# Time mixing with 64x64 output products, a two-copy state, head pairs over two banks and another order of products

**Profile.** The page is one execution under the profiler, slowest core; times in us unless marked ns, Lnnn a source line. Parts: engine busy times, 40 slices in busy tenths (PEclk is TensorE's granted clock), DMA queues, the critical chain, the costliest instruction groups (busy, mean ns, idle before and its releaser), DMA issues. The chain is left out here.

```text
span 1550.7 us, 33368 instructions
## 1 busy us (share of the span) xinstructions
PE 1300.7 (84%) x12579; PEld 1160.3 (75%) x12579; DVE 1035.3 (67%) x2978; ACT 639.1 (41%) x1770; POOL 746.9 (48%) x1036
## 2 busy tenths in 40 slices
PE   3589999999998578878888888727999999999996
PEld 1467777777777357767777767517999999999996
DVE  3678888888888356676676666434666667667664
ACT  0034444444444234434444444214445545555452
POOL 0044444444444244445555545354565665665652
PEclk9599999999999589999999999857999999999998
DMA  7120000000000300000100000012334334333322
GB/s 150 32 79 2 2 3 2 2 3 2 3 3 2 86 4 18 21 18 21 22 14 22 21 18 22 18 39 65 70 79 97 75 76 99 76 80 83 66 44 25
DMA packets 77340, 60.59 MB, mean 39 GB/s; under 512 B 37338, under 2 KB 71678, under 8 KB 77182
## 3 DMA queue, kind: packets, MB, share of 16 engines
q1 hardware_dynamic: 57214, 37.33, 9.3%
q0 software_dynamic: 19968, 21.14, 8.3%
HBM read 38.44 MB, written 19.99 MB: 38 GB/s over the span
## 5 line engine op out<-in xcount | busy, mean ns | idle before, releaser
L1849 ACT ACTIVATE d_hid<-bank,expert_b 128x246 f32<-128x246 f32 x320 | 131.7, 463 | 215.8 <-PE bank L1880 211.4
L1718 POOL DMA_INDIRECT out<-d_res,d_who x80 | 130.0, 1625 | 159.0 <-DVE d_res L1806 133.9
L1880 PE MATMUL bank<-d_xg_upper,d_w_upper 128*128 128x246 f32 x640 | 180.6, 282 | 8.7 <-DVE d_xg_lower L1769 5.2
L1778 DVE TENSOR_TENSOR d_hid_lower<-d_hid,d_hid_upper 128x492 fp32r<-128x492 f32 x160 | 103.4, 674 | 126.4 <-ACT d_hid_upper L1841 126.4
L1898 PE MATMUL bank<-d_w_upper,d_hid_upper 128*123 128x256 f32 x640 | 183.0, 286 | 0.0
L1880 PE MATMUL bank<-d_xg_lower,d_w_upper 128*128 128x246 f32 x640 | 180.2, 282 | 0.0
L1898 PE MATMUL bank<-d_w_lower,d_hid_upper 128*123 128x256 f32 x640 | 179.9, 281 | 0.0
L1880 PE MATMUL bank<-d_xg_upper,d_w_lower 128*128 128x246 f32 x640 | 179.9, 281 | 0.0
L1898 PE MATMUL bank<-d_w_upper,d_hid_lower 128*123 128x256 f32 x640 | 179.3, 280 | 0.0
L582 POOL TENSOR_TENSOR a_xf<-a_xf,a_hT 128x256 f32<-128x256 f32 x128 | 86.5, 697 | 118.3 <-DVE a_xf L643 118.3
L599 POOL TENSOR_TENSOR a_kq<-a_kq,a_tot 128x128 f32<-128x128 f32 x192 | 89.1, 476 | 94.9 <-PE bank L841 94.3
(11 more groups left out here) (293 smaller groups left out, 3452.3 us busy)
## 6 DMA issues: line engine op xcount, KB each, us to landing
expert_w<-in_L_ffn_W SPq DMA_DIRECT2D x16, 1024.0 KB, 5.3
x_stream<-in_L_attn_query SPq DMA_DIRECT2D x64, 64.0 KB, 2.2
out<-b_x SPq DMA_DIRECT2D x64, 64.0 KB, 2.7
normed<-y_stream SPq DMA_DIRECT2D x64, 64.0 KB, 2.0
wmod<-in_L_wmod SPq DMA_DIRECT2D x2, 1536.0 KB, 8.0
d_who<-lists,get POOLq DMA_INDIRECT x80, 2.4
d_rows<-normed,d_who POOLq DMA_INDIRECT x80, 2.7
out<-d_res,d_who POOLq DMA_INDIRECT x80
```

Source lines behind the costliest of these rows:

```text
L1718: pool.indirect_dma_start(out=out[:, :], out_offset=bass.IndirectOffsetOnAxis(ap=token(n, i), axis=0), in_=res[n % 2][:, i, :], in_offset= ...
L1778: dve.tensor_tensor(hs[slot % 2][1][:, fs, :], hid[:, fs, :], hs[slot % 2][0][:, fs, :], ALU.subtract).then_inc(HD[f"lower{j}"], 1)
L1849: act.activation(hid[:, f, :], m.bank[1 + j][:, (f % 2) * GROUP:(f % 2 + 1) * GROUP], ACT.Gelu_apprx_tanh, bias=m.b1[s][:, f:f + 1]).then_ ...
L1880: last = pe.matmul(m.bank[1 + f // 2][:, (f % 2) * GROUP:(f % 2 + 1) * GROUP], w1[w][:, k, f * P:(f + 1) * P], xg[slot % 2][x][:, k * GROU ...
```

**Starting point.**

| | before |
|---|---|
| median of 3 runs | 1554.15 us (1551.38 to 1554.81) |
| profiled execution, its own time | 1552.52 us |
| its span in the profile | 1550.7 us |
| TensorE matmul, share of the span | 1300.7 us, 84% |
| VectorE | 1035.3 us, 67% |
| ScalarE | 639.1 us, 41% |
| GpSimd | 746.9 us, 48% |
| granted TensorE clock, mean | 0.937 |

**Task.**

```python
h = _layernorm(x) * (1 + ca) + sa          # ca, sa: one vector for each batch entry
xx = shift(h) - h
xxx = h + xx * time_maa_x
m = tanh(xxx @ time_maa_w1); m = einsum('btfl,flc->fbtc', m, time_maa_w2)   # mw mk mv mr
xw, xk, xv, xr = [h + xx * (time_maa_i + m_i) for i in "wkvr"]
r, k, v = xr @ W_r, xk @ W_k, xv @ W_v      # 4 heads of 64 channels
w = exp(-exp(time_decay + tanh(xw @ time_decay_w1) @ time_decay_w2))
for t in range(T):                          # S: 64 x 64 for each batch entry and head
    kv = k[t][:, None] * v[t][None, :]
    y[t] = r[t] @ (S + u[:, None] * kv)
    S = w[t][:, None] * S + kv
x = x + ga * (norm_by_head(y) @ W_o)
...
```

**Modification.**

- Output: keys, attention and state are no longer spread into padded tiles. Keys times values, attention times values and queries times state are products of 64x64 blocks, one for each batch entry and head. The state has two copies that alternate, and its layout is batch entry first.
- The product with the old state is a chain of its own (`leave`), one tile behind `output`, so there is one more round at the end.
- PSUM banks are held in pairs: the two heads of a pair lie at the same place of two banks, and one VectorE instruction covers both (mask copies, diagonal, state). Output, keys times values and transposed keys share one pair.
- Norm: VectorE subtracts the mean and multiplies by the inverse deviation in one instruction; scale and shift of the modulation are applied by ScalarE when it reads the transposed tile, in four instructions of 64 columns.
- The steps of all chains have new numbers, and so the order of the products in a round is another.

The diff, cut to its core:

```diff
-    m.bank = [ctx.enter_context(nc.psum_tensor(f"bank{i}", [P, 512], FP32)) for i in range(8)]
+    m.pair = [ctx.enter_context(nc.psum_tensor(f"banks{i}", [P, 2, 512], FP32)) for i in range(4)]
+    m.bank = [m.pair[i // 2][:, i % 2, :] for i in range(8)]
...
-        att = slots("a_att", [P, KH, 2, STEPS])
-        blk = sb("a_blk", [P, HEADS, P])
-        kt = sb("a_kt", [P, BATCH, CH])
-        state = sb("a_state", [P, BATCH * KH, HEAD])
-        sdec = sb("a_sdec", [P, BATCH * KH, HEAD])
-        sblk = sb("a_sblk", [P, BATCH * KH, P])
+        att = slots("a_att", [P, 2, KH * STEPS])
+        kt = sb("a_kt", [P, CH])
+        state = [sb(f"a_state{s}", [P, BATCH, KH, HEAD]) for s in range(2)]
+        sdec = sb("a_sdec", [P, BATCH, KH, HEAD])
...
-                dve.scalar_tensor_tensor(xm[:, :], x, mv[:, 0:1], m.mod[0][:, 1, :], ALU.subtract, ALU.mult)\
-                   .then_inc(ND["xm"], 1)
-                yield 1
+                yield 2
                 dve.wait_ge(*NP("rstd", t))
-                dve.wait_ge(*ND("xm", t))
-                dve.scalar_tensor_tensor(h[:, :], xm[:, :], rstd[:, 0:1], m.mod[0][:, 0, :], ALU.mult, ALU.add)\
-                   .then_inc(ND["h"], 1)
-                yield 9
+                dve.tensor_scalar(xhat[:, :], x, mv[:, 0:1], rstd[:, 0:1], ALU.subtract, ALU.mult)\
+                   .then_inc(ND["xhat"], 1)
+                yield 7
...
-                    for j, step in enumerate(((5, 8, 12), (3, 6, 10))[c]):
+                    for j, step in enumerate((1, 4, 8)):
...
-                            for q in range(2):
-                                dve.tensor_tensor(att[slot][:, :, q, :], by_head(lbank[0][q], P), m.dmask[:, :, :],
-                                                  ALU.mult).then_inc(LD[c][f"diag{q}"], 1)
-                            dve.wait_ge(*LD[c]("diag1", t))
+                            dve.tensor_tensor(att[slot][:, :, :], lbank[0][:, :, P:2 * P],
+                                              m.dmask[:, :, :].rearrange("p (q k) s -> p q (k s)", q=2), ALU.mult)\
+                               .then_inc(LD[c]["diag"], 1)
+                            dve.wait_ge(*LD[c]("diag", t))
                             dve.sem_inc(passed["dve"], 1)
                         if i != 4:
-                            for q in range(2):
-                                dve.copy_predicated(att[slot][:, :, q, :], m.lmask[:, i, :, :], by_head(lbank[c][q]))\
-                                   .then_inc(LD[c][f"cp{i}{'ab'[q]}"], 1)
+                            dve.copy_predicated(att[slot][:, :, :],
+                                                m.lmask[:, i, :, :].rearrange("p (q k) s -> p q (k s)", q=2),
+                                                lbank[c][:, :, 0:P]).then_inc(LD[c][f"cp{i}"], 1)
...
             def output(t, slot, turn):
 
-                yield 2
+                yield 5
                 dve.wait_ge(*LD[1]("tot5", t))
-                if begun(t, 1):
+                if t:
                     dve.wait_ge(*YD("state", t - 1))
-                dve.tensor_tensor(sdec[:, :, :], state[:, :, :],
-                                  tots[slot][6][:, :].rearrange("p (n one) -> p n one", one=1)
-                                  .to_broadcast([P, KH * BATCH, HEAD]), ALU.mult).then_inc(YD["sdec"], 1)
-                yield 11
+                dve.tensor_tensor(
+                    sdec[:, :, :, :], state[(t - 1) % 2][:, :, :, :],
+                    tots[slot][6][:, :].rearrange("p (k b one) -> p b k one", b=BATCH, one=1)
+                    .to_broadcast([P, BATCH, KH, HEAD]), ALU.mult).then_inc(YD["sdec"], 1)
                 dve.wait_ge(*YE("kv", t))
                 dve.wait_ge(*YD("sdec", t))
-                dve.wait_ge(*YA("sblk1", t))
-                dve.tensor_tensor(state[:, :, :], sdec[:, :, :],
-                                  kvbank[:, CH:2 * CH].rearrange("p (n j) -> p n j", j=HEAD), ALU.add)\
+                if t:
+                    dve.wait_ge(*YA("y", t - 1))
+                dve.tensor_tensor(state[t % 2][:, :, :, :], sdec[:, :, :, :],
+                                  obank[:, :, KV:KV + P].rearrange("p b (k j) -> p b k j", j=HEAD), ALU.add)\
                    .then_inc(YD["state"], 1)
...
-                act.activation(hT[slot][:, :, :, 1:STEPS + 1],
-                               hbank[:, 0:CH].rearrange("p (k b s) -> p k b s", k=KH, b=BATCH), ACT.Copy)\
-                   .then_inc(NA["hT"], 1)
-                yield 8
+                for k in range(KH):
+                    for b in range(BATCH):
+                        n = k * P + b * STEPS
+                        last = act.activation(hT[slot][:, k, b, 1:STEPS + 1], hbank[:, n:n + STEPS], ACT.Identity,
+                                              bias=m.cm[:, 2, k, b:b + 1], scale=m.cm[:, 3, k, b:b + 1])
+                last.then_inc(NA["hT"], 1)
+                yield 7
...
             def output(t, slot, turn):
+                yield 2
+                act.wait_ge(*YE("kT", t))
+                act.activation(kt[:, :], obank[:, 0, KT:KT + CH], ACT.Copy).then_inc(YA["kt"], 1)
+
+            def leave(t, slot, turn):
                 yield 0
-                act.wait_ge(*LD[1]("cp5b", t))
-                for b in range(BATCH):
-                    act.activation(blk[:, :, b * STEPS:(b + 1) * STEPS],
-                                   att[slot][:, :, :, :].rearrange("p k q s -> p (k q) s"), ACT.Copy,
-                                   scale=m.side[:, b:b + 1]).then_inc(YA[f"blk{b}"], 1)
-                yield 1
-                act.wait_ge(*YE("kT", t))
-                for b in range(BATCH):
-                    rows = slice(b * STEPS, (b + 1) * STEPS)
-                    act.activation(kt[rows, b, :], kvbank[rows, 0:CH], ACT.Copy).then_inc(YA[f"kt{b}"], 1)
-                yield 2
-                if begun(t, 1):
-                    act.wait_ge(*YD("state", t - 1))
-                for q in range(2):
-                    act.activation(sblk[:, :, q * HEAD:(q + 1) * HEAD], state[:, :, :], ACT.Copy,
-                                   scale=m.side[:, q:q + 1]).then_inc(YA[f"sblk{q}"], 1)
-                yield 5
                 act.wait_ge(*YE("y", t))
-                act.activation(at(m.y, t), ybank[:, 0:CH], ACT.Copy).then_inc(YA["y"], 1)
+                act.activation(at(m.y, t).rearrange("p (k q j) -> p q k j", k=KH, q=2),
+                               obank[:, :, 0:P].rearrange("p q (k j) -> p q k j", k=KH), ACT.Copy)\
+                   .then_inc(YA["y"], 1)
 
             act.wait_ge(ready, 1)
-            unrolled_pipeline([(output, 4), (mix, 1), (norm, 0)], TILES, S)
+            unrolled_pipeline([(leave, 5), (output, 4), (mix, 1), (norm, 0)], TILES, S)
...
-                yield 9
-                pe.wait_ge(*ND("h", t))
+                yield 3
+                pe.wait_ge(*ND("xhat", t))
                 if begun(t, 1):
-                    pe.wait_ge(*FA("dt", t - 1))
-                for k in range(KH):
-                    last = pe.transpose(hbank[:, k * P:(k + 1) * P], h[:, k * P:(k + 1) * P], m.ident[:, :])
+                    pe.wait_ge(*NA("mt", t - 1))
+                for k in range(KH):
+                    last = pe.transpose(hbank[:, k * P:(k + 1) * P], xhat[:, k * P:(k + 1) * P], m.ident[:, :])
                 last.then_inc(NE["hT"], 1)
-                yield 16
+                yield 14
...
-                        yield 5
+                        yield 7
...
-                yield 6
+                yield 8
                 pe.wait_ge(*FP("add0", t))
-                if begun(t, 1):
-                    pe.wait_ge(*NA("mt", t))
+                if followed(t):
+                    pe.wait_ge(*NA("hT", t + 1))
...
-                yield 13
+                yield 12
                 pe.wait_ge(*FA("dt", t))
-                if followed(t):
-                    pe.wait_ge(*NA("hT", t + 1))
                 for k in range(KH):
                     last = pe.matmul(hbank[:, k * P:(k + 1) * P], m.dw2[:, k * P:(k + 1) * P], dt_[:, :],
                                      start=True, stop=True)
                 last.then_inc(FE["w"], 1)
-                yield 15
+                yield 13
...
-                    for j, step in enumerate(((3, 10, 14), (0, 4, 12))[c]):
+                    for j, step in enumerate((0, 5, 9)):
...
+            def tokens(b):
+                return slice(b * STEPS, (b + 1) * STEPS)
+
+            def channels(q):
+                return slice(q * HEAD, (q + 1) * HEAD)
+
             def output(t, slot, turn):
+                yield 4
+
+                pe.wait_ge(*LP[1]("kq5", t))
+                if t:
+                    pe.wait_ge(*YA("y", t - 1))
+                for k in range(KH):
+                    last = pe.transpose(obank[:, 0, KT + k * P:KT + (k + 1) * P], kq[slot][:, k, :], m.ident[:, :])
+                last.then_inc(YE["kT"], 1)
+                yield 6
```

(133 more changed lines are left out.)

3 lines of the change are left out of this document (removed).

**Predicted.** TensorE was taken to bound the time mixing rounds: 1.1 us less brings the period to about 12.2 us, 32 tiles save about 37 us, 1 to 2 us come back: 1554 - 36 = 1518 us, between 1490 and 1542 us.

**Effect.** New time over old: 1.0058, so slower.

| | before | after |
|---|---|---|
| median of 10 runs, same comparison | 1553.36 us (1551.38 to 1559.02) | 1564.30 us (1559.60 to 1569.94) |
| ratio, 95% interval | 1 | 1.0058 (1.0042 to 1.0074) |
| profiled execution, its own time | 1552.52 us | 1559.60 us |
| its span in the profile | 1550.7 us | 1557.8 us |
| TensorE matmul, busy | 1300.7 us | 1270.7 us |

What follows compares the result with a forecast made beforehand.

Steps and rivals of the forecast that it cites:

- The size of the cut: TensorE's output chain: wide products of 2.49 us replaced by three groups of 64x64 products, 1.38 us together; 1.1 us less per round.
- All of it lies on the engine that sets the period: Time mixing rounds: the 1.1 us cut lies wholly on TensorE, busy 147.72 of 160 us and taken to set the period.
- the idle time of 1.0 us: TensorE in one round: idle time assumed about as before, 1.0 us, and called the uncertain part.
- VectorE sheds work too: VectorE in the rounds: one norm instruction for two and one mask copy for two, so it should not become the limit.
- The slower way that was named: New order: products behind four ScalarE norm instructions wait 1.15 us, receptance product 0.5 us; round 0.55 us longer, 1572 us.
- Smaller terms: Extra round at the end and a few small products in the preparation: give back 1 to 2 us.

**Why the prediction was wrong.**

The prediction was 1518 us, by 1.1 us less TensorE time in each of 32 rounds with the idle time of TensorE taken as 1.0 us, as before. The kernel takes 1564.30 us where it took 1553.36 us, a ratio of 1.0058 (1.0042 to 1.0074). A steady round of the time mixing lasts 13.52 us where it lasted 13.37 us.

- **The size of the cut was right.** Between 300 and 460 us TensorE was busy for 147.72 of 160 us before and 133.23 us after. Times the rounds of 13.37 and 13.52 us, that is 12.34 us and 11.26 us in a round: 1.08 us less, where 1.1 us was forecast.
- **The step that failed is "All of it lies on the engine that sets the period", and with it the idle time of 1.0 us, for which no wait was worked out.** TensorE was busy for 92% of the time, and the prediction took that for the limit. When attention times values (1.10 us in a round) was left out of the kernel before, with everything else as it was, the round fell by 0.34 us only, from 13.37 to 13.03 us, and TensorE's idle time rose from 1.06 to 1.84 us. So TensorE's load set the period by 0.34 us; behind that stood a path through VectorE and GpSimd. The Trainium skill, in "Perfetto Trace Analysis", section "Identifying the Most-Contended Engine", warns that the matmul busy share is no good measure of nearness to the roofline, and for TensorE has the busy share of its weight loads used, beside its arithmetic rate. The weight loads were busy for 125.49 of 160 us before, less than VectorE's 133.43 us, and in the runs it was indeed an order with less of VectorE's work on the path that shortened the round.
- **The main cause of the measured outcome is the order of the instructions.** In the changed kernel a round is a closed chain: first product of levels 3 to 5, 0.53 us to VectorE, 7.55 us of VectorE with hardly a pause to GpSimd's addition, 0.84 us to the receptance product (xr with W_r), 4.60 us of TensorE to the next such first product, 13.52 us together. All three groups of output products stand in TensorE's round off this chain, so their cut became idle time (2.29 us, where 1.0 us was forecast). With the norm's instruction on VectorE moved in front of the levels the round was 13.08 us; with the state moved behind the last two mixes as well, and attention times values behind the receptance and key products, it was 12.56 us and the kernel took 1529.98 us, 0.9847 (0.9814 to 0.9880) of the kernel before. No operation differs between those kernels and the changed one.
- **"VectorE sheds work too" was nearly nothing.** Its busy time in a round went from 133.43 / 160 x 13.37 = 11.15 us to 130.16 / 160 x 13.52 = 11.00 us. A mask copy of 256 columns takes 434 ns, where two of 128 columns filled about 2 x 245 ns (64.7 us for 264); and the two instructions that prepare the shift mix went from 349 to 709 ns each, as told below.
- **The slower way that was named was half right.** It had a wait of products behind the norm's four ScalarE reads, and a wait of the receptance product. The wait of keys times values for ScalarE came, 0.81 us, but with the copy of the keys put ahead of the reads it went and the round fell by 0.11 us only. What counted was the wait of the receptance product for VectorE and GpSimd: it was 0.39 us, and it grew to 1.13 us when the other wait went, since the chain runs through it.
- **Smaller terms.** 1 to 2 us were put down for preparation and the extra round. The time mixing starts 2.90 us later: the eight small products that the norm's scale and shift add to the preparation lengthened a group of TensorE from 3.58 to 6.98 us, and VectorE's wait for the first part of the input went from 3.31 to 4.30 us; no run tested these apart. The end of the stage, from the last receptance product, is 4.62 us shorter in spite of the extra round. And three rounds of the profiled execution lasted 14.67 us, with TensorE's clock at half for a while; that is 3.5 of the 9.24 us that the rounds lost.

Two things stay open. One is the size of each part in the 0.15 us by which the steady round grew: the two orders have different chains, and no run put the new products alone into the old order. One part can be read, though its cause was not tested: the addition of GpSimd for which the receptance product waits in the changed kernel took 0.79 us, where the one in the old order took 0.68 us.

```profile
310.48 0.79 POOL L579 TENSOR_TENSOR a_xf<-a_xf,a_hT 128x256 f32<-128x256 f32 x1 [2.03 <-DVE a_xf L637]
...
303.53 0.68 POOL L582 TENSOR_TENSOR a_xf<-a_xf,a_hT 128x256 f32<-128x256 f32 x1 [1.68 <-DVE a_xf L643]
```

The other is what the profile does not cover: the two profiled executions differ by 7.08 us, the medians by 10.94 us. The profiled execution of the changed kernel is the fastest of its ten, 1559.60 us at a mean granted clock of 0.936, and the slowest took 1569.94 us at 0.926; whether the rest of the 10.94 us is more rounds at half the clock was not read, since one execution only has a trace.

**What to carry to other kernels.**

An engine that is busy 92% of a pipelined round may set its period by a small margin only (here 0.34 of 13.37 us). Before a cut is counted, follow one round backwards from an instruction to the same instruction of the round before, across engines, and see whether the chain runs through what is cut; a piece that stands beside a long unbroken run of another engine turns into waiting. When work is rearranged, look on the busiest following engine for instructions whose result nobody on the chain needs yet, and put them behind those that are needed, or into its pauses.

**What the hardware showed that was not expected.**

The two instructions on VectorE that prepare the shift mix read two tiles in SBUF. Rows of the groups by line, 150 to 500 us (count | busy us, mean ns of one | idle us before), the changed kernel:

```profile
L668 DVE COPY_PREDICATED a_att<-lmask,banks 128x256 f32<-128x256 int32 x129 | 56.0, 434 | 3.8
L626 DVE SCALAR_TENSOR_TENSOR a_xxx<-a_xx,maa,a_hT 128x128 f32<-128x128 f32 x50 | 33.6, 709 | 0.9
```

and the kernel before:

```profile
L675 DVE COPY_PREDICATED a_att<-lmask,bank 128x128 f32<-128x128 int32 x264 | 64.7, 292 | 3.9
L632 DVE SCALAR_TENSOR_TENSOR a_xxx<-a_xx,maa,a_hT 128x128 f32<-128x128 f32 x50 | 15.4, 349 | 0.9
```

The last row of each pair is the same instruction of the same size, and it takes twice as long after the change. In the new order the two of a round run from 310.76 us, beside GpSimd's two additions (310.48 to 311.96 us); in the old order GpSimd was idle beside them. With the state behind the last two mixes, the second of the two starts only after the additions, and the mean is 570 ns:

```profile
L625 DVE SCALAR_TENSOR_TENSOR a_xxx<-a_xx,maa,a_hT 128x128 f32<-128x128 f32 x50 | 26.6, 570 | 0.9
```

That the two engines hinder each other is inferred from these overlaps and was not tested by a run of its own. The Trainium skill, in "SBUF — State Buffer", section "SBUF: two separate sides", has a port pair that VectorE instructions with two SBUF inputs and GpSimd hold by turns for a whole instruction; the longer times here go the same way. The two instructions themselves stand behind the last mixes, off the chain; GpSimd's first addition, 0.79 us for 0.68 us, stands on it.

TensorE's clock fell in a stage where it had been full. Busy us (instructions) by stretch in the changed kernel, of TensorE matmul, weight load, VectorE, ScalarE and GpSimd, then the granted clock, DMA share and GB/s:

```profile
222.00:224.00 2.00, 1.11 (x13) 0.76 (x16) 1.85 (x8) 0.22 (x1) 0.15 (x1) 1.00 0.01 4
224.00:226.00 2.00, 1.19 (x48) 0.96 (x48) 1.87 (x7) 1.34 (x5) 2.00 (x4) 0.85 0.05 12
226.00:228.00 2.00, 2.00 (x12) 1.78 (x8) 0.91 (x3) 0.00 (x0) 0.16 (x1) 0.50 0.00 0
```

The granted clock is 1.00 (2.4 GHz) until TensorE has stood through its two long waits (busy for 1.11 and 1.19 of 2 us), and 0.50 (1.2 GHz) from 226 to 228 us; the round took 14.67 us instead of 13.52 us. Three rounds of this execution show it, and three of the kernel with the copy of the keys put earlier (15.0 us instead of 13.4 us). The same waits stand in every round of these kernels, so why the clock fell in these rounds and not in the others is not shown. In the kernel before, with 1.06 us of idle time in a round, and in the two kernels with the norm's instruction moved, with 1.88 and 1.48 us, the mean clock from 140 to 460 us is 1.00. That the idle time brings the clock down is inferred. Each such fall cost 1.15 us in the changed kernel.
